# Another order table for the steps of a cross attention

**Profile.** How to read it: one execution, slowest core, us unless ns; L and a number is a source line. 1 busy time by engine, 2 the same in 40 slices (tenths; PEclk the granted TensorE clock), 3 DMA queues, 4 the chain that set the end, 5 groups by cost and what they waited for, 6 DMA issues and landing times. The chain is left out here.

```text
span 3598.8 us, 91679 instructions
## 1 busy us (share of the span) xinstructions
PE 3251.4 (90%) x37084; PEld 2539.7 (71%) x37084; DVE 2633.8 (73%) x4773; ACT 2113.4 (59%) x4646; POOL 1229.8 (34%) x1128
## 2 busy tenths in 40 slices
PE   6999999598999659999999999999958999999995
PEld 4998888487788537777777777777745656656562
DVE  4787888477789637888888888888844666666666
ACT  2666665256667526777777777777743343535342
POOL 0545411145655542343343433333121212122221
PEclk9999999799999779999999999999969999999998
DMA  2656554245544243333333333332232000000000
GB/s 94 189 180 206 181 159 130 102 137 152 161 138 136 80 141 96 95 97 108 94 101 96 96 99 103 99 108 69 87 114 88 30 24 30 24 29 19 30 19 18
DMA packets 242186, 356.61 MB, mean 99 GB/s; under 512 B 67459, under 2 KB 149379, under 8 KB 240486
## 3 DMA queue, kind: packets, MB, share of 16 engines
q1 hardware_dynamic: 241766, 350.74, 32.5%
HBM read 240.77 MB, written 109.52 MB: 97 GB/s over the span
## 5 line engine op out<-in xcount | busy, mean ns | idle before, releaser
L1027 DVE TENSOR_TENSOR cross_p_lo<-cross_ps,cross_p_hi 125x448 f16<-125x448 f32 x768 | 468.3, 621 | 119.3 <-ACT cross_ps L960 111.9
L1020 DVE TENSOR_REDUCE cross_mx<-cross_ps 128x1 f32<-128x750 f32 x512 | 476.4, 930 | 50.0 <-PE cross_ps L879 48.7
L959 ACT ACTIVATE cross_p_hi<-cross_ps 125x448 f16<-125x448 f32 x768 | 418.3, 545 | 127.7 <-PE cross_ps L913 120.3
L960 ACT ACTIVATE cross_ps<-cross_ps 125x448 f32<-125x448 f32 x768 | 421.3, 549 | 0.0
L879 PE MATMUL cross_ps<-cross_qk_stack 96*128 96x375 f16 x1024 | 255.3, 331 | 73.4 <-DMA cross_qk_stack<-cross_spill 36.8
L1422 PE MATMUL ffn_ps_f<-ffn_xt,ffn_f_hi 128*128 128x256 f16 x1792 | 297.1, 273 | 12.6 <-ACT ffn_ht L1503 4.9
L790 PE MATMUL cross_ps<-cross_w_hi,cross_ct 128*125 128x128 f16 x3072 | 299.2, 222 | 0.0
L790 PEld LDWEIGHTS cross_ps<-cross_w_hi,cross_ct 128*125 128x125 f16 x3072 | 285.8, 138 | 3.8
L1442 PE MATMUL ffn_ps_c<-ffn_f_hi,ffn_ht 128*128 128x512 f16 x896 | 286.0, 382 | 0.0
L1121 POOL TENSOR_TENSOR cross_o_sum<-cross_o_raw 128x256 f32<-128x256 f32 x64 | 40.0, 625 | 710.7 <-ACT cross_o_raw L966 710.7
L790 PE MATMUL cross_ps<-cross_w_lo,cross_ct 128*125 128x128 f16 x1536 | 276.6, 222 | 0.0
(11 more groups left out here) (260 smaller groups left out, 9833.4 us busy)
## 6 DMA issues: line engine op xcount, KB each, us to landing
cross_spill<-cross_proj SPq DMA_DIRECT2D x64, 487.0 KB, 3.3
cross_qk_stack<-cross_spill SPq DMA_DIRECT2D x128, 243.5 KB, 3.9
cross_c_rows<-ctx SPq DMA_DIRECT2D x48, 500.0 KB
causal_spill<-causal_proj SPq DMA_DIRECT2D x64, 224.0 KB, 2.1
causal_qk_stack<-causal_spill SPq DMA_DIRECT2D x128, 112.0 KB, 2.3
self_spill<-self_proj SPq DMA_DIRECT2D x64, 224.0 KB, 2.1
self_qk_stack<-self_spill SPq DMA_DIRECT2D x128, 112.0 KB, 2.2
cross_qk_stack<-cross_spill SPq DMA_DIRECT2D x64, 187.5 KB, 4.7
```

Source lines behind the costliest of these rows:

```text
L959: act.activation(p_hi[:, n % 4, :], scores, ACT.Exp, scale=EXP_SCALE)
L960: act.activation(scores, scores, ACT.Exp, scale=EXP_SCALE).then_inc(exp_done, 1)
L1020: dve.tensor_reduce(mx[:, place(b, g), t, h:h + 1], ps_qk[:, :, 0:KT // 2], AX.XY, ALU.max).then_inc(max_done, 1)
L1027: dve.tensor_tensor(p_lo[:, n % 4, :], ps_st[0:KC, st_bank(g, n), 0:2 * T], p_hi[:, n % 4, :], ALU.subtract).then_inc(lo_done, 1)
```

**Old kernel.**

- time, median of 3 runs: 3594.62 us (3594.36 to 3601.93)
- profiled execution, its own time: 3600.54 us
- its span: 3598.8 us, 91679 instructions
- TensorE busy: 3251.4 us (90%)
- VectorE busy: 2633.8 us (73%)
- ScalarE busy: 2113.4 us (59%)
- GpSimd busy: 1229.8 us (34%)
- TensorE busy from 1600 to 2400 us, by stretches of 200 us: 192.08, 190.95, 192.15, 191.99 us
- one reduction for a maximum (L1020, VectorE): 930 ns, 512 of them

**Reference program.**

```python
Q = split(q_in @ wq + bq, Sq)          # Sq = 224
K = split(k_in @ wk + bk, Sk)          # Sk = 750
V = split(v_in @ wv + bv, Sk)
scores = jnp.einsum('bhqd,bhkd->bhqk', Q, K) / HD ** 0.5
probs = jax.nn.softmax(scores, axis=-1)
ctx = jnp.einsum('bhqk,bhkd->bhqd', probs, V)
...
x = _ln(x + h, ln2_g, ln2_b)
```

**Patch.** The four lines of the cross attention's order table are replaced. Each holds the same kinds of events, with the counts of maxima, scores, values and projections unchanged. Projections stand between maxima in most places, and two of the three splits of context rows stand at the head of the second and third steps (`splitc0`, `splitc1`). Loads, the spill, the residual rows and the stack move as well, and `E0` and `E1` change places among their neighbours. The look-ahead numbers in the last line stay.

```diff
-    "cross": (("E1 q M0 S2 S3 V0 k0a M1 V1 k0b V2 M2 S4 k1a M3 k1b spill S5 M4 load row S6 V3 S7 v0a S8 V4 V5 E0 M5 "
-                 "v0b S9 residual V6 V7 V8 M6 S10 S11 v1 V9 M7 S0 stack S1 V10 V11 splitx",
-                 "E1 S2 k0a k0b M0 norm q M1 S3 row S4 S5 V0 V1 k1a M2 V2 V3 k1b apply S6 V4 S7 V5 v0a M3 E0 S8 S9 V6 "
-                 "M4 v0b V7 M5 S10 V8 S11 V9 x0 M6 S0 v1 x1 V10 spill stack M7 V11 S1 splitc0 c0 loadc0",
-                 "q M0 S2 row E1 S3 k0a M1 V0 S4 V1 k0b k1a M2 S5 k1b S6 V2 spill loadc1 M3 V3 S7 V4 S8 V5 E0 v0a M4 "
-                 "S9 v0b splitc1 V6 M5 S10 S11 V7 c2 V8 M6 c3 S0 V9 c1 V10 M7 stack v1 S1 V11",
-                 "E1 q M0 S2 row S3 k0a V0 M1 S4 V1 V2 S5 loadc2 k0b M2 k1a k1b V3 store S6 V4 V5 M3 S7 E0 S8 v0a M4 "
-                 "spill V6 S9 splitc2 V7 S10 v0b M5 S11 v1 c4 V8 V9 M6 V10 stack S0 c5 V11 M7 S1"),
+    "cross": (("E1 S2 V0 k0a M0 k0b M1 S3 q V1 M2 load row V2 S4 k1a M3 S5 k1b S6 residual V3 V4 M4 S7 S8 v0a S9 V5 "
+                 "M5 E0 v0b V6 S10 spill V7 V8 M6 S11 V9 S0 v1 splitx V10 M7 stack V11 S1",
+                 "splitc0 norm S2 E1 q k0a V0 V1 M0 S3 k0b M1 S4 k1a apply k1b S5 M2 V2 spill V3 V4 row S6 S7 v0a M3 "
+                 "S8 v0b V5 M4 E0 S9 loadc0 V6 S10 V7 V8 x0 M5 S11 v1 c0 V9 M6 S0 x1 V10 V11 M7 S1 stack",
+                 "splitc1 q E1 M0 S2 row S3 V0 V1 k0a M1 S4 k0b S5 k1a M2 V2 S6 k1b S7 V3 M3 loadc1 V4 S8 V5 S9 E0 c2 "
+                 "v0a spill M4 S10 V6 v0b M5 S11 V7 V8 c1 V9 c3 M6 S0 v1 S1 V10 V11 M7 stack",
+                 "E1 S2 q V0 V1 M0 S3 row S4 k0a M1 V2 k0b k1a M2 S5 k1b S6 M3 splitc2 V3 V4 S7 V5 E0 spill S8 v0a V6 "
+                 "M4 S9 stack S10 V7 v0b c4 M5 V8 S11 V9 V10 S0 M6 loadc2 S1 c5 v1 V11 M7 store"),
                (3, 2, 1, 2)),
```

**Forecast.** The prediction took TensorE as the bound in the third attention; 0.9 + 1.1 - 1.2 = 0.8 us a batch, about 13 us over 16 batches, less a little for queues, gave 11 us: 3584 us, range 3570 to 3602 us.

**Outcome.** The edit hardly moved the run time (-0.26%).

The kernel with the new table takes 3591.17 us (median of 20 runs, 3581.49 to 3606.51); the kernel before, run beside it 20 times, 3600.41 us. The ratio is 0.9974, 95% interval 0.9961 to 0.9986, or about 9 us. The profiled execution itself took 3588.81 us with a span of 3587.0 us.

A forecast was written before the change was run, and what follows sets the result against it.

The forecast's parts named there:

- Only TensorE's idle time can move, as no instruction is added or removed: Third attention: TensorE is busy about 96% of the steady stretch; with instructions unchanged, only its idle time can change.
- The maxima's waits for VectorE fall by 0.9 us a batch: Where two maxima stand close, TensorE waits some 1.7 us a batch; spreading them was to save 0.9 us.
- The stack's waits fall by 1.1 us a batch: Fourth step's stack waits, about 1.5 us a batch; sending the third step's context load ahead of the spill saves 1.1 us.
- Evacuations cost 1.2 us a batch: First and second steps: ScalarE's evacuating copies have less time between values, behind queued exponentials, costing 1.2 us a batch.
- The sum: 0.9 + 1.1 - 1.2 = 0.8 us a batch, about 13 us for 16 batches, 11 us after other engines' queues.

**Why the forecast time held, though one of its two gains did not come.**

The measured outcome is 9 us of 3600 (ratio 0.9974, 3591.17 us), inside the forecast range of 3570 to 3602 us, and its main cause is the new order of compute: the order in which scores, values, projections, maxima and evacuations stand. It was not tried by itself, but between two measured kernels it is nearly the whole difference (a row's and a norm's place differ too). With the new order of transfers and the splits at the heads of steps, but the old order of compute, the kernel took 3631 us (ratio 1.0096); the new table, which adds the compute order, has 0.9974. In that company the compute order is worth 1.2%, about 44 us. There TensorE's waits from 1380 to 2560 us fell from 45.5 to 22.0 us for the stack and from 19.4 to 10.4 us for VectorE's maxima, and rose by 4.2 us for evacuations.

The other two parts give no gain together. On the old compute order the splits alone are worth nothing (1.0004), the transfers alone cost 5.8% (1.0576), and both together cost 1.0%. The splits are nevertheless needed: with them put back late, the new table has 1.0214 instead of 0.9974.

Point by point:

- **Only TensorE's idle time can move, as no instruction is added or removed.** This step failed in part. Idle time did fall: from 1380 to 2560 us it was 49.9 us before and 40.9 us after. But in a batch at full clock TensorE's busy time fell as well, from 78.2 to 77.5 us for about the same number of matmuls (1064 and 1062). That is 0.7 of the 1.4 us by which the two batches differ, and the forecast had no term for it. It goes with the compute order: with the old order but the new transfers and splits, full-clock batches had 78.0 to 78.1 us busy; with the new order and one load put behind the stack, 77.2 to 77.5. It shows in the values' matmuls, 384 of them in either batch: 31.5 us busy before, 30.3 us after, at unchanged length of one, while other groups rose a little. Why this is so was not shown; and as the ends of matmuls are modelled in the profile, the split between busy and idle is rougher than the length of the batch.
- **The maxima's waits for VectorE fall by 0.9 us a batch.** The size was right. In that stretch they fell from 23.8 to 10.4 us, 13.4 us in about 14.5 batches of 81.4 us. That this alone shortens the batch was not shown: four maxima moved in the old table took away 4.9 us of waits and brought 6.7 us of others, and the ratio was 0.9993.
- **The stack's waits fall by 1.1 us a batch.** This step failed. They were 22.5 us before and 22.0 us after. The forecast named the load of context rows that now goes, in the second step, between the spill (projected q and k written to memory) and the stack (the same read back), and left at most 0.4 us a batch of stack waits for it and all else (1.1 of about 1.5 us were to go). It cost all that the moves in the other steps had gained: the wait left the start of the fourth step and appeared, at 1.3 to 2.3 us, once a batch at the start of the third. With that load alone put behind the stack, its 187.5 KB part landed 4.1 us after issue instead of 9.5 us, TensorE did not wait for the stack at all in this stretch, and the kernel took 3556.3 us, ratio 0.9878. The load thus costs the new table 1.0%, more than the whole change gained.
- **Evacuations cost 1.2 us a batch.** The mechanism was right: the values' matmuls wait for ScalarE's copy in the two steps that the forecast named, by 0.21 us in the middle of the second and 0.15 us at the start of the first. The term was mis-sized. It measured 4.2 us in the stretch, 0.3 us a batch.
- **The sum.** The forecast was 0.9 + 1.1 - 1.2 = 0.8 us a batch. By the waits it came to 0.9 + 0 - 0.3 = 0.6 us, and by batches at full clock to about 1.3 us (81.4 to 80.1). The missing gain and the smaller cost offset each other, and the fall in busy time, about 0.7 us a batch, makes up the rest of the 1.3 us. In time, 11 us were forecast and 9 measured; that the two agree so well is luck, as one gain was missing, one cost had a quarter of its forecast size, and one gain was not foreseen.
- **The splits.** The forecast gave them no term, and alone they deserve none. Beside the new transfers they are a condition worth 86 us: with the splits late again in the new table, one late split holds a load in SyncE's list for up to 6.0 us, the stack behind it comes late, and TensorE stands idle for 6.6 to 7.4 us in twelve of the batches. A reader of the old trace had the first sign of it: SyncE's loads waited 96.5 us for GpSimd there. That cost next to nothing: with the early splits on the old table this wait fell to 22.7 us and the ratio was 1.0004. In its second step the old table has the stack ahead of the load.

On the load between spill and reload, the Trainium skill (DMA: Bandwidth & Descriptors, "Issuing engines are not separate DMA queues") states that transfers end up on the same 16 DMA engines and interleave with each other, whichever engine started them. The trace fits this: with 500 KB issued 0.5 us ahead, the last part of the stack landed 9.5 us after its issue; with that load put behind, 4.1 us after its issue.

Still open are which part of the compute order does the work, the wider spacing of the maxima or the later place of the first maximum behind the last k projection, and how much of the 9 us any single move brings.

**What to carry to other kernels.**

A queue that works in order makes every transfer behind a waiting one wait too: before moving a load ahead of something urgent, look at what the load itself waits for, and at how many bytes it puts in front. Parts of a reordering are not additive (here 1.0004 and 1.0576 gave 1.0096 together), so undo them one by one from the new kernel as well as adding them one by one to the old. A wait that leaves one step can come back in the next with the same total; compare totals by releaser over a whole period. And compare the busy time of a whole period as well as its idle time: the same matmuls in another order took 0.7 us less of a batch here.

**What the hardware showed beyond that.**

A wait on TensorE can cost more than its length. With the splits late in the new table, it stood idle for 6.57 us, and the granted clock was 0.50 in the following 5 us, the lower of the two levels (1.2 of 2.4 GHz); a pair of maxima took 0.81 instead of 0.49 us. In the twelve batches with such a wait TensorE was busy about 80.3 us instead of 77.5.

Idle stretches near 2 us did this only sometimes. In the new table the five waits for the stack of 1.90 us and more were each followed by 5 us at a mean clock of 0.66, and the eight of 1.84 us and less by 5 us at 1.00; a batch with a fall took 82.0 to 82.4 us instead of 79.9 to 80.5. In the kernel before, waits of 1.62, 2.13 and 2.36 us were followed by a mean clock of 0.66, 0.50 and 0.68, and one of 2.04 us by 1.00. So the length of the wait alone does not decide it. The stretch around the 1.84 us wait in the new table (clock third from the end):

```profile
2222.00:2227.00 5.00, 3.89 (x40) 2.84 (x41) 3.35 (x7) 2.34 (x6) 3.54 (x3) 1.00 0.01 3
```

The 2.13 us wait in the kernel before, and the stretch around it:

```profile
2082.88 0.81 PE L879 MATMUL cross_ps<-cross_qk_stack 96*128 96x375 f16 x2 [2.13 <-DMA cross_qk_stack<-cross_spill]
```

```profile
2082.00:2087.00 5.00, 4.12 (x15) 2.22 (x16) 2.46 (x4) 1.88 (x4) 4.16 (x3) 0.58 0.00 0
```

The Trainium skill (TensorE: Matmul & The Clock Gate, "What's actually happening") states that the array's clock is gated by how busy it has recently been. The traces agree in kind: with the stack waits gone the clock was 1.00 and the steady batches took 78.3 to 78.8 us.
